# A four-layer graph network on one core: path layer with packed indices and attribute rows sorted ahead, and the first layer's row sum made in its dense-up stage

## The diff under test

Four things change together.

1. Dense-up adds the bent row to the row of `x` in place (`keep_sum`) and stores the sum in `x1`. A load of `x` into a buffer now waits for the store from that buffer. `gin_out` loads `x1` in place of `x`, makes no normalisation, and adds the turned product to the loaded sum in one VectorE operation per tile in place of two.
2. The attribute rows are gathered and stored in sorted order on GpSimd's queue during `gin_down`. The path stage loads them in plain 2 MB transfers.
3. The path stage's VectorE prepares two groups before batch 0; the other two are prepared at terms 16, 32 and 48 of batch 0. Both start offsets of a term are packed into one integer, and four target segments into another, and taken apart by shifts and masks in registers.
4. The block that loaded and split the folded weights is gone. Two are loaded raw during the path stage and split at the start of the messages; the third is loaded in the message stage and split at the start of the last layer.

```diff
 # gin_up, SyncE
-                    sp.wait_ge(relued, tiles_two_before(g))
+                    wait_uses(sp, x_stored[par], 16 * i)
                     load_group(sp, xin[:, par], x, g, tail, loaded[par])
+                def body(g, par, i, slot, lap, tail, nxt):
+                    if nxt:
+                        load(*nxt)
+                    sp.wait_ge(added, tile_done(g, tiles_of(tail) - 1))
+                    store_group(sp, t.x1, xin[:, par], g, tail, x_stored[par])
 # gin_up, VectorE
+                def keep_sum(g, par, tail):
+                    for k in range(tiles_of(tail)):
+                        nc.vector.tensor_tensor(xin[:, par, k, :], xin[:, par, k, :], h[:, par, k, :], ALU.add).then_inc(added, 1)
                     measure_y(g, tail, range(HALF, HC))
+                    if nxt:
+                        keep_sum(nxt[0], nxt[1], nxt[-1])
 # gin_up, ScalarE
                     a.wait_ge(combined, tiles_two_before(g))
+                    a.wait_ge(added, tiles_two_before(g))
 # gin_down, GpSimd
+def sort_attributes(nc, pl, t, edge_attr, rows, got, kept):
+    def keep(pair):
+        pl.wait_ge(got[pair % 3], 32 * (pair // 3 + 1))
+        pl.dma_start(t.attr_sorted[pair * 2 * P:(pair + 1) * 2 * P, :].rearrange("(k p) d -> p k d", p=P), rows[:, pair % 3]).then_inc(kept[pair % 3], 16)
+    for pair in range(ET // 2):
+        if pair >= 3:
+            pl.wait_ge(kept[pair % 3], 16 * (pair // 3))
+        for k in range(2):
+            nc.gpsimd.indirect_dma_start(out=rows[:, pair % 3, k, :], out_offset=None, in_=edge_attr,
+                                         in_offset=bass.IndirectOffsetOnAxis(ap=t.eid[0][:, pair * 2 + k:pair * 2 + k + 1], axis=0)).then_inc(got[pair % 3], 16)
+        if pair:
+            keep(pair - 1)
...
 # gin_out
-                    load_group(sp, xin[:, slot], x, g, tail, loaded[slot])
+                    load_group(sp, xin[:, slot], t.x1, g, tail, loaded[slot])
...
-                    norm_root(nc, a, norm, t, g, par, tiles_of(tail))
-                    a.wait_ge(norm.ready, group_done(g))
-                    a.wait_ge(added, tiles_two_before(g))
-                    for k in range(tiles_of(tail)):
-                        nc.scalar.activation(h[:, par, k, :], xin[:, slot, k, :], ACT.Relu, bias=norm.shift[:, par, k:k + 1],
-                                             scale=norm.scale[:, par, k:k + 1]).then_inc(relued, 1)
...
-                    norm_statistics(nc, v, norm, xin[:, slot], g, par, tiles_of(tail))
-                    norm_coefficients(nc, v, norm, g, par, tiles_of(tail))
...
-                        nc.vector.tensor_tensor(h[:, par, k, :], h[:, par, k, :], psum[4 * par + k][:].rearrange("p c n -> p (c n)"), ALU.add).then_inc(added, 1)
-                    for k in range(tiles):
-                        v.wait_ge(added, tile_done(g, k))
-                        nc.vector.tensor_tensor(out[:, par, k, :], xin[:, slot, k, :], h[:, par, k, :], ALU.add).then_inc(finished, 1)
+                        nc.vector.tensor_tensor(out[:, par, k, :], xin[:, slot, k, :], psum[4 * par + k][:].rearrange("p c n -> p (c n)"), ALU.add).then_inc(finished, 1)
 # path_products, SyncE
+                def load_attr(batch):
+                    if batch >= 2:
+                        sp.wait_ge(multiplied, PATHS * (batch - 1))
+                    sp.dma_start(attr[:, batch % 2], t.attr_sorted[batch * BT * P:(batch + 1) * BT * P, :].rearrange("(k p) d -> p k d", p=P)).then_inc(attr_loaded[batch % 2], 16)
+                for view, whole in raw:
+                    sp.dma_start(view[:], whole).then_inc(raw_loaded, 16)
 # path_products, GpSimd
-                for batch in range(2):
+                for batch in range(BATCHES):
                     gather_rows(batch)
-                    gather_attr(batch)
...
 # path_products, VectorE
+                        if batch == 0 and n in (16, 32, 48):
+                            prepare_second(n // 16 - 1)
-                        if n % 2 == 0:
-                            _, at = nc.values_load_multi_w_load_instructions(pair_at[0:1, n:n + 2, :].rearrange("o a b -> o (a b)"), engines=[mybir.EngineType.DVE],
-                        one, two = at[2 * (n % 2)], at[2 * (n % 2) + 1]
+                        if n % 4 == 0:
+                            _, at = nc.values_load_multi_w_load_instructions(pair_at[0:1, n:n + 4], engines=[mybir.EngineType.DVE],
+                        one, two = (at[n % 4] >> 9).with_bounds(min_val=0, max_val=D - EXT), (at[n % 4] & (D - 1)).with_bounds(min_val=0, max_val=D - EXT)
-                for g in range(4):
+                for g in range(2):
                     statistics(g)
                     norm_coefficients(nc, v, norm, g, g % 2, GT)
 # path_products, TensorE
-                        if n % 4 == 0:
-                            _, at = nc.values_load_multi_w_load_instructions(sum_at[0:1, n:n + 4], engines=[mybir.EngineType.PE], min_val=0, max_val=(SEG - 1) * BT * EXT,
+                        if n % 16 == 0:
+                            _, at = nc.values_load_multi_w_load_instructions(sum_at[0:1, n // 4:n // 4 + 4], engines=[mybir.EngineType.PE], min_val=0, max_val=SEG ** 4 - 1,
+                        segment = (at[n % 16 // 4] >> (4 * (n % 4))) & (SEG - 1)
-                        nc.tensor.matmul(total[:, DS(at[n % 4], BT * EXT)], t.ident[:], term[:, done % TERMS, :], start=False, stop=False).then_inc(accumulated, 1)
+                        nc.tensor.matmul(total[:, DS(segment * (BT * EXT), BT * EXT)], t.ident[:], term[:, done % TERMS, :], start=False, stop=False).then_inc(accumulated, 1)
 # sum_messages (the same split of one weight stands at the start of last_layer)
+                for n, (high, low) in enumerate(weights):
+                    nc.vector.tensor_copy(high[:], raw[n][:]).then_inc(weight_halved, 1)
+                    v.wait_ge(weight_halved, n + 1)
+                    nc.vector.tensor_tensor(low[:], raw[n][:], high[:].bitcast(F32), ALU.subtract).then_inc(weight_split, 1)
 # gnn_program
-            complete_and_load(nc, t, "folds", [], [
-                (whole, halves[0][:], halves[1][:]) for whole, halves in zip(t.folded, [own] + ends)])
```

More of the change, by code:

```diff
@@ L1078, in gin_up @@
         consts, own_ready, indexed, sent = sem("consts"), sem("own_ready"), sem("indexed"), sem("sent")
+        added, x_stored = sem("added"), [sem(f"x_stored{p}") for p in range(2)]
         loaded, gathered = [sem(f"loaded{p}") for p in range(2)], [sem(f"gathered{p}") for p in range(2)]
@@ L1091, in load @@
                 def load(g, par, i, slot, lap, tail):
-                    sp.wait_ge(relued, tiles_two_before(g))
+                    wait_uses(sp, x_stored[par], 16 * i)
                     load_group(sp, xin[:, par], x, g, tail, loaded[par])
-                each_node_group(sp, load)
+                def body(g, par, i, slot, lap, tail, nxt):
[3 more added lines that the diff above has]
+                    store_group(sp, t.x1, xin[:, par], g, tail, x_stored[par])
+                node_groups(sp, load, body)
+                sp.wait_ge(x_stored[0], 16 * (NG // 2))
+                sp.wait_ge(x_stored[1], 16 * (NG // 2 + 1))
             @block.gpsimd
@@ L1113, in _ @@
                 v.sem_inc(combined, TILE_CREDIT)
+                v.sem_inc(added, TILE_CREDIT)
                 v.sem_inc(split, TILE_CREDIT)
@@ L1144, in start @@
                     lows(g, par, tail)
+                    keep_sum(g, par, tail)
                 def body(g, par, i, slot, lap, tail, nxt):
@@ L1423, in keep_source_shares, with gin_down @@
     sp.wait_ge(x.stored, 16)
-def gin_down(nc, t, up_stats, g1, be1, w2, b2, coef, stats):
+def sort_attributes(nc, pl, t, edge_attr, rows, got, kept):
[10 more added lines that the diff above has]
+            keep(pair - 1)
+    keep(ET // 2 - 1)
+    for slot in range(3):
+        pl.wait_ge(kept[slot], 16 * len(range(slot, ET // 2, 3)))
+def gin_down(nc, t, up_stats, g1, be1, w2, b2, coef, stats, edge_attr):
     with ExitStack() as ctx:
@@ L1443, in gin_down @@
         zeros, const = sb("zeros", [P, D]), sb("const", [P, D])
+        attr = sb("attr", [P, 3, 2, D])
+        attr_got, attr_kept = [sem(f"attr_got{s}") for s in range(3)], [sem(f"attr_kept{s}") for s in range(3)]
         zeros_made, zeroed, const_got = sem("zeros_made"), sem("zeroed"), sem("const_got")
@@ L1484, in _ @@
                 fetch_degrees(nc, pl, t, fetched, listed)
+                sort_attributes(nc, pl, t, edge_attr, attr, attr_got, attr_kept)
             @block.scalar
@@ L1589, in _, with gin_out @@
                 source_counts(nc, pe, source, psum[0])
-def gin_out(nc, t, x, coef):
+def gin_out(nc, t, coef):
     with ExitStack() as ctx:
@@ L1608, in gin_out @@
         fetched, listed = sem("fetched"), sem("listed")
-        activated, relued, turned, added, finished = (sem(s) for s in ("activated", "relued", "turned", "added", "finished"))
```

(108 more changed lines are left out.)

11 lines of the change are left out of this document (4 added, 7 removed).

## The computation

```python
edge_index = jnp.stack([src, dst])
h = jnp.maximum(_layernorm(x, axis=-1), 0.0)              # layer 0 (GIN)
#   agg = segment_sum(h[src], dst);  g = (1 + eps) * h + agg
#   g = relu(batch_norm(g @ W1 + b1));  g = relu(batch_norm(g @ W2 + b2));  return h + g
x = x + L0(h, ...)                                        # so x1 = x + h + g
h = jnp.maximum(_layernorm(x, axis=-1), 0.0)
x = x + L1(h, ...)                                        # layer 1: two graph convolutions
h = jnp.maximum(_layernorm(x, axis=-1), 0.0)
#   layer 2: x1 = h[src] and x2 = edge_attr, both as (edges, 16 segments, 32); 64 paths (i1, i2, i3)
#   contrib = coeffs[None, :, None] * x1[:, i1, :] * x2[:, i2, :]
#   edge_out.at[:, i3, :].add(contrib);  out.at[dst].add(edge_out)
x = x + L2(h, edge_attr_512, coeffs, src, dst, paths)
h = jnp.maximum(_layernorm(x, axis=-1), 0.0)
#   layer 3: segment means of h[src] - edge_attr over dst and of h[dst] - edge_attr over src,
#   products with three folded 512 x 512 weights, then z where z >= 0 else slope * z
x = x + L3(h, edge_attr_512, ...)
```

## Baseline

| | busy, us (share of the span) |
|---|---|
| TensorE matmul | 2526.0 (81%) |
| VectorE | 1963.3 (63%) |
| ScalarE | 1213.6 (39%) |
| GpSimd | 971.0 (31%) |
| DMA, mean rate | 638.26 MB, 204 GB/s |

### One profiled run, no edit

The page is one execution under the profiler, slowest core; times in us unless marked ns, Lnnn a source line. Parts: engine busy times, 40 slices in busy tenths (PEclk is TensorE's granted clock), DMA queues, the critical chain, the costliest instruction groups (busy, mean ns, idle before and its releaser), DMA issues. The chain is left out here.

```text
span 3128.4 us, 37783 instructions
## 1 busy us (share of the span) xinstructions
PE 2526.0 (81%) x11495; PEld 1979.8 (63%) x11495; DVE 1963.3 (63%) x4531; ACT 1213.6 (39%) x2009; POOL 971.0 (31%) x939
## 2 busy tenths in 40 slices
PE   6749999994999994334599957997689289995998
PEld 3317888883888884331477726875456178884887
DVE  7556666554644456885588706766676266663887
ACT  2254444442343434656355531111322144432554
POOL 0332112105600004004222143322853346652443
PEclk8779999997999996658799988998799689997999
DMA  3365445537766646877677487986664457866774
GB/s 116 120 238 201 175 164 192 169 119 248 271 227 243 223 180 226 308 261 243 233 233 238 143 287 280 318 285 214 220 160 93 126 142 169 178 104 169 248 244 156
DMA packets 255658, 638.26 MB, mean 204 GB/s; under 512 B 28506, under 2 KB 31777, under 8 KB 242316
## 3 DMA queue, kind: packets, MB, share of 16 engines
q1 hardware_dynamic: 151760, 345.63, 31.1%
q0 software_dynamic: 62960, 168.04, 21.9%
q10 hardware_dynamic: 40800, 122.89, 10.1%
HBM read 372.57 MB, written 263.91 MB: 203 GB/s over the span
## 5 line engine op out<-in xcount | busy, mean ns | idle before, releaser
L154 PE MATMUL down_ps<-down_zh,down_wl 128*128 128x512 f32 (+1 forms) x640 | 250.5, 391 | 18.6 <-DVE down_zl L1537 18.6
L154 PE MATMUL gcn_rps<-gcn_wh,gcn_al 128*128 128x512 f32 x632 | 251.8, 398 | 10.1 <-DVE gcn_al L1790 10.0
L154 PE MATMUL up_yps<-up_ah,up_wl 128*128 128x512 f32 (+1 forms) x640 | 250.2, 391 | 1.4 <-DVE up_al L1135 1.4
L155 PE MATMUL down_ps<-down_zl,down_wh 128*128 128x512 f32 (+1 forms) x640 | 250.2, 391 | 0.0
L156 PE MATMUL down_ps<-down_zh,down_wh 128*128 128x512 f32 (+1 forms) x640 | 250.1, 391 | 0.0
L156 PE MATMUL up_yps<-up_ah,up_wh 128*128 128x512 f32 (+1 forms) x640 | 247.7, 387 | 0.0
L156 PE MATMUL gcn_rps<-gcn_wh,gcn_ah 128*128 128x512 f32 x632 | 247.3, 391 | 0.0
L155 PE MATMUL gcn_rps<-gcn_wl,gcn_ah 128*128 128x512 f32 x632 | 247.1, 391 | 0.0
L155 PE MATMUL up_yps<-up_al,up_wh 128*128 128x512 f32 (+1 forms) x640 | 245.4, 383 | 0.0
L1530 DVE CAST down_zh<-down_z 128x512 fp32r<-128x512 f32 (+1 forms) x160 | 67.7, 426 | 217.0 <-PE down_ps L156 198.0
L1140 DVE BATCH_NORM_STATS2 stats<-up_y 128x512 f32 (+2 forms) x160 | 105.1, 677 | 149.5 <-ACT up_y L1184 149.5
(11 more groups left out here) (429 smaller groups left out, 6565.3 us busy)
## 6 DMA issues: line engine op xcount, KB each, us to landing
y<-up_y ACTq DMA_DIRECT2D x38, 1024.0 KB, 3.8
down_z<-y SPq DMA_DIRECT2D x19, 2048.0 KB, 10.3
sides<-down_const SPq DMA_DIRECT2D x20, 1024.0 KB
seg_a<-gcnseg_out SPq DMA_DIRECT2D x20, 1024.0 KB, 6.0
up_x<-in_x SPq DMA_DIRECT2D x19, 1024.0 KB, 5.6
y<-down_y ACTq DMA_DIRECT2D x19, 1024.0 KB, 4.6
out_x<-in_x SPq DMA_DIRECT2D x19, 1024.0 KB, 7.8
out_u<-y SPq DMA_DIRECT2D x19, 1024.0 KB, 10.4
```

The lines of the kernel that those rows point to most:

```text
L154: nc.tensor.matmul(out, wl, ah, start=first, stop=False)
L155: nc.tensor.matmul(out, wh, al, start=False, stop=False)
```

## A guess before measuring

The prediction took VectorE to pace the first layer's last stage, with DMA the limit after the change. Terms: 30 + 15 + 21 - 6 - 2 = 58 us off 3126.8, so 3069 us, 8 in 10 between 3040 and 3094.

## Measured

The kernel now needs 2.7% less time.

The changed kernel takes 3042.48 us (median of four, 3036.34 to 3043.93), beside 3127.04 us of the kernel before. The ratio is 0.9727, 95% interval 0.9707 to 0.9747: 84.6 us less. The profiled execution spans 3042.0 us, so between the two traces lie 86.4 us.

| stretch | before, us | after, us | difference |
|---|---|---|---|
| start to first dense-up product | 244.2 | 244.6 | +0.4 |
| dense-up, first to last product | 462.2 | 467.1 | +4.9 |
| to the first dense-down product | 43.8 | 42.8 | -1.0 |
| dense-down, first to last product | 439.5 | 437.4 | -2.1 |
| to the first transpose of the first layer's last stage | 23.9 | 24.2 | +0.3 |

What follows compares the result with a forecast made beforehand.

Steps and rivals of the forecast that it cites:

- The first layer's last stage: First layer's last stage: VectorE sets the pace, then DMA becomes the limit; roughly 200 us shrink to 170, a gain of 30 us.
- The path stage: Path stage: first term starts 22 us earlier, moved statistics take back about 7; a gain of 15 us.
- The first term: Path stage: the first term, at 2214.89, can start once batch 0's rows are bent at 2193.20; 22 us.
- The statistics moved into batch 0: Path stage, batch 0: the statistics moved there take back about 7 us of the earlier start.
- Register packing: Path stage terms: packing the indices in registers is taken as neutral.
- The block of folded weights: Block from 2468.59 to 2489.65 disappears, splits hide under the first gathers of the messages; a gain of 21 us.
- Dense-up: Dense-up: about 2.5 us more VectorE work per group stays under TensorE's turning; charged 0.3 us a group, 6 us.
- Dense-down: Dense-down: 21 MB more traffic with DMA at 0.65 and TensorE full; charged 2 us for late loads.

## Looking back

### Why the forecast held, and which of its terms were too small

The forecast was 3069 us (3040 to 3094) and the measured time 3042.5 us: the direction and the range held, but the gain was 84.6 us where 58 were forecast, and the time lies near the range's low end. Between the profiled executions lie 86.4 us, 28 more than the sum; 22 of these are one term.

**The first layer's last stage, forecast at 30 us, gave 52 us. This is the main cause of the outcome.** VectorE set its pace before: with statistics, coefficients and the second add put back there alone, and ScalarE's second activation still away, the kernel took 3092.4 us and the stage 185.3 us from first to last transpose, beside 188.1 us before and 142.0 us after the change. That the stage would then be bound by DMA was right too: with only a quarter of the sum rows loaded, 2.36 MB a group in place of 3.15 MB, the stage fell to 109.8 us and the kernel to 3010.6 us. What failed is the size. The forecast took the mean share of 0.82 at 310 GB/s, scaled it to a share of 1 (378 GB/s, 164 us for a stage of 200 us) and added 6 us on top. The measured stage ran at 413 GB/s at a share of 1.04, and took 152.9 us from the first load of `y` to the last transpose, where it had taken 199.0; 199.0 x 310 / 413 = 149 us is nearly that. The rate could have been read before the change: single slices of the stage already moved 405 to 415 GB/s, between slices at 174 to 264 GB/s where the queues waited for VectorE. A mean over both is no measure of what the queues can do. The Trainium skill, "DMA: Bandwidth & Descriptors", section "Where 436 GB/s comes from", puts the ceiling of the 16 ports at 435 GB/s. The trace agrees: slices of the changed stage move up to 427 GB/s. The same section says that for transfers between HBM and SBUF the HBM side binds, at about 358 GB/s, one core's half of what its stack moves. On this single core it did not, with 413 GB/s over 50 us; the measurement decides. Another 6.1 us came from the stage's end, which the forecast left out: from the start of the last transpose to the issue of the last store passed 7.8 us with two adds for each tile, and 1.6 us with one.

**The path stage was forecast at 15 us net and gave 17.3, by other parts than forecast.** The first term was to start 22 us earlier; it starts 17.1 us earlier, counted from the first gather (41.5 us to 24.4). The start after two groups does this, by exclusion: with the attribute gathers back in the path stage but the early start kept, it was 23.6 us, and with the indices unpacked 24.6; no run took the early start back alone. Of the missing 5 us, nearly 4 are that the first group's gathered rows now land 11.4 us after the first gather in place of 7.6, with four new loads (two of attribute rows, two of weights) issued beside them; whether these loads are the reason wasn't measured. The statistics moved into batch 0 were charged 7 us, and batch 0 became 9.8 us longer (30.5 to 40.3 us). More than that came back in a place the forecast didn't look at: batches 1, 2 and 3 took 97.5 us together before and 84.8 us after. That is the gathers and stores of attribute rows, gone from beside the terms. With them put back the kernel took 3055.0 us, 12.5 us more, and these batches 97.6 us. The rest, some 2.5 us lost, lies in the last batch and between batches. So the net of 17.3 us is near the forecast's 15 by luck: two steps came out about 5 and 3 us worse, and a gain of 12.7 us wasn't in it. Register packing was taken as neutral, and unpacked the kernel took 3041.9 us, the same within the interval.

**The block of folded weights was forecast at 21 us and gave 20.1**, from the last product of the path's terms to the first message product (87.6 to 67.5 us). The splits hide under the first gathers: VectorE still waits 6.41 us for rows after them.

**Dense-up was charged 6 us and cost 4.9.** The argument was that 2.5 us more of VectorE work per group stay under TensorE's turning, tile by tile. The trace shows just that: the combine now ends 0.8 us before the turning does, the turning takes 2.25 us in place of 1.91, and a group 24.10 us in place of 23.72. With dense-up and the last stage both as before, dense-up took 462.1 us again (462.2 before the change, 467.1 with it), and the kernel 3086.5 us.

**Dense-down was charged 2 us for late loads and cost nothing that can be measured.** Its products take 437.4 us beside 439.5, and 438.7 with the attribute gathers taken out of it again, although DMA runs at 380 GB/s beside 236 in the window of the attribute gathers. TensorE is busy for all 50 us in both: a load of `z` is issued a group ahead, and a landing time of 11.6 us in place of 10.3 is far less than a group's 22 us.

### What to carry to other kernels

Before an engine's work is taken out of a stage, read the next limit from the stage's best slices and not from its mean: where one engine holds the queues back, the mean rate hides what they reach (310 beside 413 GB/s here). Traffic that isn't needed beside a stretch whose engines wait for each other every few terms belongs beside a stretch where TensorE is full and loads are issued a group ahead: the same 21 MB cost 12.5 us in the path stage, over the 10.5 MB of plain loads that now stand there in their place, and nothing measurable in dense-down. An engine's start condition is worth a look of its own: waiting for two batches' rows and statistics where one is needed held the first term back by 17 us. But work that is only moved comes back as a cost, here 9.8 us in batch 0.

### What the runs showed of the hardware that was not expected

- One core sustained 413 GB/s over two 50 us windows at a DMA share of 1.04, with loads and stores mixed, and up to 427 GB/s in a slice of 4.25 us.
- With gathers and stores of attribute rows beside them, VectorE's runs of terms break at its register loads, for 0.3 to 1.5 us each: after every second term unpacked, after every fourth packed. Without these gathers and stores TensorE takes the 64 terms of each of the last four batches without a break, in 27.9 us unpacked and in 27.8 to 28.7 us packed. A full queue alone isn't the reason: the DMA share was 1.05 at 239 GB/s in a stretch where VectorE paused, and 1.05 at 255 GB/s in a stretch where TensorE was busy throughout. What makes these gathers and stores different is open.
